# Four layers of cross-attention on one core: the normed layer's softmax, scores and squares written another way

## The diff under test

In the normed layer:

- The exponentials are transposed as they are. The inverse sums are written eight times for each head (`rec_normed`), four tiles of them are transposed (`recs`), ScalarE copies them to `group_out`, and VectorE multiplies the outputs by them (`kept`).
- GpSimd adds the two halves of each head's 77 exponentials (`half`) into 39 numbers, and VectorE sums those.
- Queries and keys are kept as a rounded part and a rest, and the scores are the sum of three products. The rest of the keys is laid out by GpSimd, one batch at a time (`lows`); VectorE subtracts for the rest of the queries (`newx`). The scores lie in PSUM as two halves with a gap.
- For the mean of squares x is transposed, and ScalarE squares it and sums in one instruction.

At the start of the kernel the context is rounded, and its rest subtracted, in two halves, and the first context product waits for each half as it comes to it; the order of the three products of a context pass is another, and the warming products have other sizes (512 and 512, 512, 128 columns in place of 512, 512, 512). The four lists of steps are written anew, in all layers. The diff without the lists and the smaller definitions:

```diff
 FIRST_HEADS = -(-512 // KEYS)
+NORMED_HALF = HK // 2
+NORMED_AT = (0, 3 * 512 - NORMED_HALF)
 SCORE_COLS = [(0, 512), (512, 512), (1024, HK - 1024)]
...
 inv = sb("inv", [P, TILES])
+group_out = lent("group_out", [P, 2, SEQ])
 ctx_sb = sb("ctx_sb", [KEYS, BATCH, CTX])
...
 value_copies = spare[:, BK + SEQ:2 * BK + SEQ]
-key_copies, xsq = spare[:, 0:BK], spare[:, BK:BK + SEQ]
+key_copies, xsq = kT_hi[:, 0], spare[:, BK:BK + SEQ]
+key_lows = spare[:, 2 * BK + SEQ:3 * BK + SEQ]
 group_values = spare[:, BATCH * HK // 2:BATCH * HK // 2 + BATCH * (GK + 2 * REST)].rearrange("p (b n) -> p b n", b=BATCH)
+lows = lent("lows", [P, BATCH, NCHUNK, C], F32R)
+group_lows = lows[:, :, NCHUNK // 2:].rearrange("p b c n -> p b (c n)")[:, :, 0:2 * GK]
 vw = sb("vw", [P, BATCH, NCHUNK, C])
...
 rec = sb("rec", [P, RING, HEADS])
+rec_normed = sb("rec_normed", [P, TPB, HEADS, NORMED_HDIM])
+pairs_in_rest = lent("pairs_in_rest", [P, HEADS, KEYS // 2 + 1])
 rest = sb("rest", [P, REST_RING, 2 * 8 * OTHER])
...
 def _(pe):
-    def keep_warm(n):
-        for _ in range(n):
-            nc.tensor.matmul(ps[:, OUT_BANK], xsq[:, 0:P], xsq, start=True, stop=True)
+    def keep_warm(*columns):
+        for n in columns:
+            nc.tensor.matmul(ps[:, OUT_BANK, 0:n], xsq[:, 0:P], xsq[:, 0:n], start=True, stop=True)
     def take(step, l, n, i=0):
...
                 at = place(b) * KEYS
-                mm = nc.tensor.transpose(ps[:, bank + kc, at:at + KEYS], ctx_sb[:, b, kc * P:(kc + 1) * P], order[:])
+                mm = nc.tensor.transpose(ps[:, bank + kc, at:at + KEYS], ctx_sb[:, b, kc * P:(kc + 1) * P], order)
             mm.then_inc(s_full, 1)
-        keep_warm(1)
-    def context_product(bank, l, name, p, u):
+        keep_warm(128)
+    def wait_context(n):
+        if n == 0:
+            pe.wait_ge(s_half_hi, 1)
+        elif n == 2:
+            pe.wait_ge(s_half_lo, 1)
+        elif n == 3:
+            pe.wait_ge(s_act, BY_ACT["ctx", 0, 0, 0])
+        elif n == 5:
+            pe.wait_ge(s_dve, BY_DVE["ctx", 0, 0, 0])
+    def context_product(bank, l, name, p, u, first=False):
         hi, lo = halves(w_hi, l, name, p), halves(w_lo, l, name, p)
...
         passes = [(part[:, kc, at], context[:, kc])
-                  for kc in range(KC) for part, context in ((hi, ctx_hi), (hi, ctx_lo), (lo, ctx_hi))]
+                  for kc in range(KC) for part, context in ((hi, ctx_hi), (lo, ctx_hi), (hi, ctx_lo))]
         for n, (part, context) in enumerate(passes):
+            if first:
+                wait_context(n)
             mm = nc.tensor.matmul(ps[:, bank + u, 0:BK], part, context, start=(n == 0), stop=(n == len(passes) - 1))
...
     def k(l, p):
...
         wait_split(l, "wk", p)
-        if p == 0:
-            pe.wait_ge(s_dve, BY_DVE["ctx", 0, 0, 0])
+        if l == NORMED + 1 and p == 0:
+            pe.wait_ge(s_lows, BATCH)
         for u in range(1 if l == NORMED else 2):
-            context_product(bank, l, "wk", p, u)
+            context_product(bank, l, "wk", p, u, first=(l == 0 and p == 0 and u == 0))
     def v(l, p):
...
     def group_scores(l, t):
...
         if j == 0:
-            pe.wait_ge(s_act, BY_ACT["newx", l - 1, b, 0])
+            pe.wait_ge(s_dve, BY_DVE["newx", l - 1, b, 0])
             pe.wait_ge(s_blocks, 1)
+            pe.wait_ge(s_lows, b + 1)
         pe.wait_ge(s_shift, 2 * (l * TILES + t))
-        for step, (half, at, n) in enumerate(((0, 512, 104), (1, 1024, 208), (0, 0, 512), (1, 616, 408))):
+        cols = slice(j * P, (j + 1) * P)
+        keys, low_keys = group_keys[place(b) // 2][:, place(b) % 2], group_lows[:, b]
+        passes = ((xT_hi, keys), (xT_hi, low_keys), (xT_lo, keys))
+        rest_of_half = 2 * GK - 512
+        def product(half, step, bank, to, at, n):
             rows = slice(HDIM * half, HDIM * half + HDIM)
-            keys = group_keys[place(b) // 2][rows, place(b) % 2, at - 2 * GK * half:at - 2 * GK * half + n]
-            if step == 3:
-                pe.wait_ge(s_first, t + 1)
-            mm = nc.tensor.matmul(ps[:, at // 512, at % 512:at % 512 + n], queries[rows, b, j * P:(j + 1) * P],
-                                  keys, start=True, stop=True)
-            if step == 0:
-                mm.then_inc(s_first, 1)
+            x_, keys_ = passes[step]
+            return nc.tensor.matmul(ps[:, bank, to:to + n], x_[rows, b, cols], keys_[rows, at:at + n],
+                                    start=(step == 0), stop=(step == 2))
+        product(0, 0, 1, 0, 512, rest_of_half)
+        product(1, 0, 2, 0, rest_of_half, 512)
+        product(0, 1, 1, 0, 512, rest_of_half)
+        product(0, 2, 1, 0, 512, rest_of_half).then_inc(s_first, 1)
+        product(0, 0, 0, 0, 0, 512)
+        product(1, 1, 2, 0, rest_of_half, 512)
+        product(0, 1, 0, 0, 0, 512)
+        product(1, 2, 2, 0, rest_of_half, 512)
+        product(0, 2, 0, 0, 0, 512).then_inc(s_half_scores, 1)
+        pe.wait_ge(s_first, t + 1)
+        for step in range(3):
+            mm = product(1, step, 1, 512 - rest_of_half, 0, rest_of_half)
         mm.then_inc(s_scores, 1)
...
         if not end:
-            pe.wait_ge(s_prob, l * TILES + t + 1)
+            if l == NORMED:
+                pe.wait_ge(s_exp, l * TILES + t + 1)
+            else:
+                pe.wait_ge(s_prob, nth("sum", l, t) - (TILES if l > NORMED else 0))
         bank = take("turn", l, n)
...
             mm.then_inc(s_group, 1)
+    def turn_inverses(l, b):
+        bank = take("recs", l, b)
+        pe.wait_ge(s_rec, nth("sum", l, TPB * b + TPB - 1))
+        for j in range(TPB):
+            mm = nc.tensor.transpose(ps[:, bank, j * P:(j + 1) * P], rec_normed[:, j].rearrange("p h d -> p (h d)"),
+                                     ident_sb)
+        mm.then_inc(s_full, 1)
     def project(l, b):
...
         pe.wait_ge(s_kept, b + 1)
-        nc.tensor.matmul(ps[:, bank], wo_normed, group_out[:, b], start=True, stop=True).then_inc(s_full, 1)
+        nc.tensor.matmul(ps[:, bank], wo_normed, group_out[:, b % 2], start=True, stop=True).then_inc(s_full, 1)
     def output(l, n):
...
     def sums(l, g):
         bank = take("sums", l, g)
-        pe.wait_ge(s_xsq, g + 1)
+        pe.wait_ge(s_resid, nth("residual", l - 1, g))
         for j in range(TPB):
-            mm = nc.tensor.matmul(ps[:, bank, j:j + 1], xsq[:, j * P:(j + 1) * P], ones[:], start=True, stop=True)
+            mm = nc.tensor.transpose(ps[:, bank, j * C:(j + 1) * C], xT[:, g, j * P:(j + 1) * P], ident_sb)
         mm.then_inc(s_full, 1)
...
                  "scores": scores,
-         "turn": turn, "o": group_outputs, "proj": project, "out": output, "newx": query, "sums": sums, "rows": rows_of_x})
+         "turn": turn, "o": group_outputs, "recs": turn_inverses, "proj": project, "out": output, "newx": query, "sums": sums, "rows": rows_of_x})
 @block.scalar
...
     def turn_ctx(l, _):
         bank = slot_banks("ctx", l, 0)
-        act.wait_ge(s_full, FULL["ctx", l, 0, 0])
-        nc.scalar.copy(ctx_hi[:], ps[:, bank:bank + 2, 0:BK]).then_inc(s_act, 1)
+        for kc in range(KC):
+            act.wait_ge(s_full, FULL["ctx", l, 0, 0] - 1 + kc)
+            nc.scalar.copy(ctx_hi[:, kc], ps[:, bank + kc, 0:BK]).then_inc(s_half_hi if kc == 0 else s_act, 1)
     def k(l, p):
...
     def split_x(l, g):
...
         if l == NORMED - 1:
-            if g >= 1:
-                act.wait_ge(s_full, FULL["sums", NORMED, g - 1, 0])
-            nc.scalar.activation(xsq, xT[:, g], ACT.Square).then_inc(s_xsq, 1)
             bank = slot_banks("newx", l, g)
             act.wait_ge(s_full, FULL["newx", l, g, 0])
-            nc.scalar.copy(queries[:, g], ps[:, bank]).then_inc(s_act, 1)
+            nc.scalar.copy(xT_hi[:, g], ps[:, bank]).then_inc(s_act, 1)
             return
         nc.scalar.copy(xT_hi[:, g], xT[:, g]).then_inc(s_xhi, 1)
-    def group_outputs(l, n):
-        b = n // 3
-        act.wait_ge(s_group, b + 1)
-        nc.scalar.copy(group_out[:, b], ps[:, OUT_BANK]).then_inc(s_kept, 1)
-    def keep_sums(l, g):
+    def keep_inverses(l, b):
+        bank = slot_banks("recs", l, b)
+        act.wait_ge(s_full, FULL["recs", l, b, 0])
+        if b >= 2:
+            act.wait_ge(s_full, FULL["proj", l, b - 2, 0])
+        nc.scalar.copy(group_out[:, b % 2], ps[:, bank]).then_inc(s_act, 1)
+    def sum_squares(l, g):
         bank = slot_banks("sums", l, g)
         act.wait_ge(s_full, FULL["sums", l, g, 0])
-        nc.scalar.copy(sumsq[:, TPB * g:TPB * (g + 1)], ps[:, bank, 0:TPB]).then_inc(s_act, 1)
+        for j in range(TPB):
+            last = nc.scalar.activation(ps[:, bank, j * C:(j + 1) * C], ps[:, bank, j * C:(j + 1) * C], ACT.Square,
+                                        accum_out=sumsq[:, TPB * g + j:TPB * g + j + 1])
+        last.then_inc(s_act, 1)
     def rows_of_x(l, b):
...
     def turn_ctx(l, _):
         bank = slot_banks("ctx", l, 0)
-        dve.wait_ge(s_act, BY_ACT["ctx", l, 0, 0])
```

(127 more changed lines are left out.)

112 lines of the change are left out of this document (49 added, 63 removed).

## The program it belongs to

```python
q, k, v = hidden @ Wq, context @ Wk, context @ Wv      # split into 16 heads of 64
logits = einsum('bhqd,bhkd->bhqk', q, k) * 64 ** -0.5 + col_bias   # bias at four keys, by two masks
out = einsum('bhqk,bhkd->bhqd', softmax(logits), v)
x = out @ Wo + bo + x
```

```python
xn = x * rsqrt(mean(x * x) + eps) * norm_w
q = xn @ wq                                   # 4 groups x 4 heads x 8
k, v = cond @ wk, cond @ wv                   # 4 groups x 8
attn = softmax(einsum('btgrd,bsgd->bgrts', q, k) * 8 ** -0.5)
x = x + einsum('bgrts,bsgd->btgrd', attn, v) @ wo
```

## The kernel as it stood

| what | before |
|---|---|
| median of 3 runs | 412.25 us |
| the profiled execution, its own time | 411.71 us |
| its span | 409.8 us |
| TensorE (PE) busy | 399.5 us, 97% |
| VectorE (DVE) busy | 351.0 us, 86% |
| ScalarE (ACT) busy | 248.1 us, 61% |
| GpSimd (POOL) busy | 218.1 us, 53% |
| share of PE in the chain that ended last | 88% |
| share of DVE in it | 7% |

### One profiled run, no edit

The page is one execution under the profiler, slowest core; times in us unless marked ns, Lnnn a source line. Parts: engine busy times, 40 slices in busy tenths (PEclk is TensorE's granted clock), DMA queues, the critical chain, the costliest instruction groups (busy, mean ns, idle before and its releaser), DMA issues.

```text
span 409.8 us, 7095 instructions
## 1 busy us (share of the span) xinstructions
PE 399.5 (97%) x2828; PEld 304.1 (74%) x2828; DVE 351.0 (86%) x450; ACT 248.1 (61%) x401; POOL 218.1 (53%) x177
## 2 busy tenths in 40 slices
PE   8989999999999999998999999999999999999997
PEld 4878876767555656674886877877589769999997
DVE  5869999999989999997899999999578997999650
ACT  4756683655455568657769766555655745753352
POOL 1633499544846464646567528445635642654440
DMA  8331110000000000021210010101110000000000
GB/s 273 118 91 41 54 51 2 0 2 1 2 0 0 2 0 2 26 53 53 77 53 2 2 52 2 51 2 52 50 28 2 0 2 2 14 13 14 26 14 27
DMA packets 8680, 12.85 MB, mean 31 GB/s; under 512 B 942, under 2 KB 3451, under 8 KB 8648
## 3 DMA queue, kind: packets, MB, share of 16 engines
q1 hardware_dynamic: 8472, 12.02, 9.7%
q10 hardware_dynamic: 176, 0.39, 0.3%
HBM read 11.35 MB, written 1.05 MB: 30 GB/s over the span
## 4 chain that ended last, share of the span: by engine, by line
PE 88%; DVE 7%; ACT 3%; issue 1%; DMA 1%; DVEq 0%
PE ps L607 20%; PE ps L658 16%; PE ps L618 15%; PE ps L482 10%; PE ps L678 9%; PE ps L586 4%; PE ps L510 3%; DVE mx L918 2%; DVE prob L928 2%; PE ps L562 2%; PE ps L636 2%; ACT pT L776 2%; PE ps L528 1%; DVE tot L935 1%; PE ps L643 1%; PE ps L431 1%
## 5 line engine op out<-in xcount | busy, mean ns | idle before, releaser
L928 DVE TENSOR_TENSOR prob<-ps,mx 128x539 f32<-128x539 f32 (+1 forms) x128 | 96.3, 795 | 6.4
L918 DVE TENSOR_REDUCE mx<-ps 128x16 f32<-128x1232 f32 x64 | 92.0, 1438 | 3.0 <-PE ps L586 1.2
L776 ACT COPY pT<-ps 128x512 f32<-128x512 f32 x128 | 68.7, 591 | 38.8 <-PE ps L618 37.9
L1045 POOL TENSOR_TENSOR prob<-prob,rec 128x1024 f32<-128x1024 f32 x48 | 91.7, 1911 | 0.0
L935 DVE TENSOR_REDUCE tot<-prob 128x16 f32<-128x1232 f32 x64 | 91.1, 1424 | 0.1
L792 ACT ACTIVATE prob<-prob 128x1232 f32<-128x1232 f32 x48 | 59.2, 1240 | 31.4 <-DVE prob L928 31.2
L658 PE MATMUL ps<-pT,vw 128*128 128x512 f32 (+1 forms) x160 | 76.2, 598 | 0.0
L618 PEld LDWEIGHTS ps<-vectors_sb,prob 128*128 128x128 f32 (+1 forms) x544 | 60.6, 140 | 17.8 <-issue 14.7
L618 PE MATMUL ps<-vectors_sb,prob 128*128 128x128 f32 (+1 forms) x544 | 71.4, 274 | 0.9 <-ACT pT L776 0.6
L1043 POOL TENSOR_TENSOR rest<-prob,rec 128x208 f32<-128x208 f32 x48 | 26.5, 551 | 85.4 <-DVE rec L937 84.0
L970 POOL TENSOR_TENSOR w_lo<-w_sb,w_hi 128x512 fp32r<-128x512 f32 (+1 forms) x28 | 35.0, 1258 | 44.9 <-ACT w_hi L712 34.7
(11 more groups left out here) (113 smaller groups left out, 573.0 us busy)
## 6 DMA issues: line engine op xcount, KB each, us to landing
w_sb<-in_w SPq DMA_DIRECT2D x36, 256.0 KB, 2.6
xT<-in_x SPq DMA_DIRECT2D x4, 256.0 KB, 5.5
out_x<-out_sb SPq DMA_DIRECT2D x7, 128.0 KB, 1.8
ctx_sb<-in_ctx ACTq DMA_DIRECT2D x1, 308.0 KB
w_sb<-in_w SPq DMA_DIRECT2D x2, 128.0 KB, 2.1
vectors_sb<-in_vectors SPq DMA_DIRECT2D x1, 205.5 KB, 4.8
out_x<-out_sb SPq DMA_DIRECT2D x2, 64.0 KB, 1.5
pT<-in_ranks ACTq DMA_DIRECT2D x1, 70.1 KB
```

The costliest lines, as they stand in the source:

```text
L776: last = nc.scalar.copy(to[:, 4 * i:4 * i + 4], ps[:, bank + i].rearrange("p (c n) -> p c n", n=P))
L918: nc.vector.tensor_reduce(mx[:, t % RING], by_heads, AX.X, ALU.max).then_inc(s_max, 1)
L928: nc.vector.tensor_tensor(by_head(prob[:, t % RING])[:, heads], by_heads[:, heads], mx[:, t % RING, heads].unsqueeze(2).to_broadcast([P, n ...
L1045: nc.gpsimd.tensor_tensor(middle, middle, by_two.to_broadcast([P, PAIRS, 2, HALF]), ALU.mult).then_inc(s_prob, 1)
```

## Timing with the edit

Run time went up by 0.78%.

The kernel after takes 415.61 us (median of 7 runs, 415.12 to 416.06) against 412.25 us before (7 runs). The ratio is 1.0078, with a 95% interval of 1.006 to 1.0095: it is slower, where the prediction had 405.7 us and a range up to 410.0 us.

What follows compares the result with a forecast made beforehand. It took TensorE and VectorE together to bound the kernel between 105 and 185 us. Gains of 3 to 4 us (TensorE), 2 to 3 us (VectorE) and 1 us (start) made -6.5 us: 405.7 us, range 400.5 to 410.0.

Steps and rivals of the forecast that it cites:

- the wide reciprocal: VectorE, normed layer: writing 128 inverse numbers instead of 16 takes about 0.38 us instead of 0.25, +2 us.
- the halved sums: VectorE, normed layer: each tile's sum reads 624 numbers instead of 1,232, 1.4 us becoming about 0.7, 16 times, -11 us.
- VectorE's sum: VectorE's forecast gains and costs from the change, netting about -3 us.
- the subtractions for queries and the multiplications of outputs: VectorE, normed layer: four of each, like a 0.74 us operation, plus one small one for the keys, +6 us.
- TensorE was to lose 4.5 us: TensorE, normed layer: cheaper scores less added transposes, squares about even, net about -4.5 us.
- the scores: TensorE, normed layer: three faster-streaming products take 1.0 us a tile instead of 1.40, -6 us for 16 tiles.
- transposes of the inverse sums: TensorE, normed layer: 16 added transposes to turn the inverse sums, about +1.6 us.
- the squares: TensorE's work for the mean of squares: about even, no gain or loss.
- The rival that a tile's twelve small products would take 1.8 us: TensorE, normed layer: smaller score products bound by weight loads; part of a 414.5 us case, no chance of its own.
- The way through the buffers: Four-buffer ring: turns wait only for the exponentials, so both engines lose less to waiting; no separate size.
- The strongest way to the other side: Weight-load-bound score products and VectorE waiting on GpSimd: +6 against -4 us, 414.5 us; chance of over 0.5% slower 0.06.
- The start: Kernel start: a smaller warming product and a first context product starting on half a context, about -1 us.

## Review

### Why the prediction was wrong

**The main cause.** The change is slower because VectorE got more work where it was already nearly full. From the last tile of layer 0 to the first of layer 2, the stretch of the normed layer, it was busy 88.15 of 95.99 us before and 92.02 of 99.25 us after. The inverse sums are written eightfold, and a reciprocal over 128 numbers takes 0.953 us where one over 16 takes 0.253 us: 16 times, +11.2 us. That alone, put into the kernel before, made it 8.2 us slower (419.9 us against 411.7). The kernel after with reciprocals over 16 numbers (it leaves seven outputs in eight undivided) took 411.7 us, level with before: 3.3 us came back by the ratios to before, 3.9 us by the times. What the wide reciprocals cost VectorE used up the 10.1 us that the halved sums saved it.

**The step that failed, first.** The prediction put the wide reciprocal at about 0.38 us, +2 us in sum, a size for which it had no row. It took 0.95 us, +11.2 us, so the term was five times too small. From 16 to 128 numbers the time grows by 0.700 us, 6.25 ns a number, where VectorE's subtractions grow by 0.97 ns a number (720 ns for 539, 869 for 693). I had priced the reciprocal like a plain operation. The Trainium skill, page "VectorE: DVE Perf Modes", section "First, the fixed hardware budget", says that the reciprocal is an iterative division with a repeat count of 8; a cost by number of several times a subtraction's fits that, and the two rows here give the size. The other terms of VectorE's sum were fair: the halved sums saved 10.1 us (91.1 to 81.0 us) against 11, and the subtractions for queries and the multiplications of outputs cost 2.7 and 2.6 us against about 6 with the keys. The sums, in the kernel before and in the kernel after:

```profile
L935 DVE TENSOR_REDUCE tot<-prob 128x16 f32<-128x1232 f32 x64 | 91.1, 1424 | 0.1
```

```profile
L1022 DVE TENSOR_REDUCE tot<-prob 128x16 f32<-128x1232 f32 x48 | 68.3, 1423 | 0.0
L1022 DVE TENSOR_REDUCE tot<-pairs_in_rest 128x16 f32<-128x624 f32 x16 | 12.7, 794 | 0.3
```

With the reciprocal right the prediction's own sum gives about +6 us for VectorE instead of -3. The totals show +4.4 us (351.0 and 355.4), since two things that it left out went the other way: the subtractions of the maxima, in two equal halves in the normed layer, took 1.3 us less (101.7 to 100.4 us), and the rests of the weights 1.1 us less (3.7 to 2.6 us).

**The step that failed, second.** That TensorE and VectorE bind the normed layer together was right, but TensorE was to lose 4.5 us: 6 in the scores, at 1.0 us a tile, less 1.6 for transposes of the inverse sums. The scores took 1.23 us in place of 1.40, under 3 us for 16 tiles. TensorE's busy time with the scores alone, in the kernel before and in the kernel after (from 100 to 210 us of each: busy us and instructions of TensorE and of its weight loads, granted clock, DMA share, GB/s):

```profile
100.00:210.00 110.00, 23.50 (x128) 13.01 (x128) 1.00 0.08 25
```

```profile
100.00:210.00 110.00, 20.70 (x192) 17.73 (x192) 1.00 0.07 20
```

That is 2.8 us instead of 6. Those transposes kept TensorE busy for 2.5 us instead of 1.6, and the squares were not even but 1.5 us cheaper (4.0 to 2.5 us). In sum TensorE was busy 1.4 us less in the stretch, not 4.5. The rival that a tile's twelve small products would take 1.8 us is refuted. But this small saving means that a second limit lies close behind: with reciprocals over 16 numbers VectorE had 83.2 us of work and the stretch still lasted 95.7 us, and only with one score product in place of three as well did it shrink to 90.1 us and the kernel to 406.4 us. So even with the reciprocal priced right, the forecast of 405.7 us was out of reach: the change without the wide reciprocal is level with before.

**The way through the buffers.** The prediction counted on turns (transposes of the probabilities) that no longer wait for sum, reciprocal and product, so that both engines lose less to waiting. They no longer wait so, but nothing shows a gain from it: VectorE's waits for TensorE's scores in that stretch went from 1.2 to 2.3 us, and TensorE's time without work in it from 1.4 to 6.1 us. The strongest way to the other side, for which +6 us against -4 us give 414.25 us and not 414.5, came near the measured 415.6 us by luck. It named small products bound by their weight loads and a wait of VectorE for GpSimd. Neither is how the kernel became slower: a tile's products took 1.23 us, the trace shows no wait of VectorE for the pairs in that stretch, and with GpSimd's sums of pairs taken away and VectorE summing all numbers the kernel took 424.4 us, 8.7 us more.

**The start.** Forecast -1 us, measured -0.64 us at the first maximum, and -0.89 us where the first context product starts (9.31 and 8.42 us): the direction was right; no run takes its parts one by one. The product of 1.79 us that shrinks is the third warming product, not the second, as the prediction had it. Two warming products instead of one now stand ahead of the small products that VectorE waits for, whose results it takes up at 5.72 us instead of 4.65; that ate part of what the shorter third product and the halves gave.

**What stays open.** Layers 2 and 3 take 1.0 us longer after (from the first to the last tile of these layers the lag behind the kernel before grows from 2.24 to 3.28 us, and it lies between 1.6 and 3.9 us from tile to tile). Their tiles do the same work; their steps stand in another order. That the order is the cause was only argued: no run put the old order of these layers back, nor that of the normed layer, where the lag jumps by 2.5 us between its tiles 7 and 8 with the wide reciprocals and by 2.9 us without them. What the new order costs or saves there is open.

### What to carry to other kernels

When an operation is made wider so that another engine can use its result, price it by a row of the same operation at two sizes, or treat its price as unknown; a neighbour of another kind says little, and a reciprocal is dear by the number (6.25 ns here, against 0.97 of a subtraction). In a stretch where one engine is busy nine tenths of the time, add up all that the change brings to and takes from that engine before anything else, and then ask what the second engine still has to do: it caps what the first can gain. To move work to an idle engine pays here (without the pairs the kernel took 8.7 us more), provided that the repetition that the new layout wants isn't put on the busy one.

### What the runs showed of the hardware

- VectorE's reciprocal: 953 ns over 128 numbers a partition, 253 ns over 16. It was 952 to 954 ns each of the 16 times, also the 13 times that a sum of pairs began on GpSimd 0.1 to 0.25 us after it; none began while such a sum already ran.
- A copy of the same 128 numbers on VectorE, from and to SBUF, took 226 ns when GpSimd was quiet. Thirteen of 16 began 0.17 or 0.18 us after GpSimd's 1.28 us sum of two inputs; they took 1.18 to 1.19 us (1,184 ns in the median of all 16) and ended with GpSimd's operation. The profile counts all of it as busy. The Trainium skill, page "Advanced Engine Details and Errata", section "Mode Summary", notes that VectorE's second SBUF port is shared with GpSimd, so that GpSimd's instructions and VectorE's two-port modes block each other. The trace agrees, with those two numbers; that the copy ran in such a mode is not seen in it.
- Three products of rounded parts on half the rows took 1.23 us a tile (to TensorE's next work) where one float32 product over the same scores took 1.40 us, and one product of rounded parts 0.80 us: the time is not in proportion to the products.
